# Order of VectorE's operations in a fused WKV and mixture-of-LoRA kernel

### What does this kernel compute?

```python
# x, ctx: [64, 256, 1024] f32; w, u: [1024]
def wkv(w, u, k, v):            # a scan over time, per channel
    def step(carry, kv_t):
        p, q, o = carry
        kt, vt = kv_t
        no = maximum(o, u + kt)
        A, E = exp(o - no), exp(u + kt - no)
        y = (A * p + E * vt) / (A * q + E)
        no2 = maximum(w + o, kt)
        A2, E2 = exp(w + o - no2), exp(kt - no2)
        return (A2 * p + E2 * vt, A2 * q + E2, no2), y
    ...
def ffn(x, W, gate_w, A, B):    # 8 experts of rank 16, the best 2 of each token
    out = x @ W.T
    probs = softmax(x @ gate_w.T)
    topk_w, topk_idx = top_k(probs, 2)
    topk_w = topk_w / sum(topk_w)
    wmat = einsum('tk,tke->te', topk_w, one_hot(topk_idx, 8)) * 16.0
    hw = einsum('th,erh->etr', x, A) * wmat.T[:, :, None]
    return out + einsum('etr,eor->to', hw, B)

x = x + wkv(w, u, layernorm(x), ctx)
x = x + ffn(layernorm(x), W, gate_w, A, B)
```

### Which lines change?

Three moves in VectorE's order.

In odd quarters `low_hw` goes from behind den to behind the scans of p. In the last quarter the two `low_x` of the next tile go from behind the transposes to ahead of them. The final addition of output half 0 goes from the start of the next quarter to between the two transposes of the quarter in which it is summed; that of half 1 stays at the start of the next quarter. No operation is added or left out, and no other engine's program changes.

```diff
-            def turn_in(b, q):
+            def turn_keys(b, q):
 
                 if q == 0:
                     wait(dve, e_moved[b.slot(2)], b.count_of_slot(MOVED, MOVED))
                 wait(dve, S["ek_ready"], b.count(PAIRS, q - 1))
                 turn(e_t, e_quad, b, q, S["e_turned"])
+
+            def turn_values(b, q):
+
                 if q == 0:
                     wait(dve, ctx_loaded[b.slot(2)], b.count_of_slot(16 * QUADS, 16 * QUADS))
                 wait(dve, S["ekv_ready"], b.count(PAIRS, q - 1))
...
                     if q == 0 and s.ago(3).real:
-                        evacuate(s.ago(3), 1, 0)
                         evacuate(s.ago(3), 1, 1)
                     if q == 2 and ffn.real:
-                        evacuate(ffn, 0, 0)
                         evacuate(ffn, 0, 1)
...
-                    if o == 1 and ffn.real:
-                        low_hw(ffn, j)
                     if s.real:
                         wait(dve, S["ekv_ready"], n)
                         sums(p_ps, ekv, q, S["p_ready"])
+                    if o == 1 and ffn.real:
+                        low_hw(ffn, j)
...
                     coming = (s, q + 1) if q < PAIRS - 1 else (s.ago(-1), 0)
-                    if coming[0].real and q != 1:
-                        turn_in(*coming)
+                    if q == 1 and s.ago(1).real:
+                        residual(s.ago(1), 0, 0)
+                        residual(s.ago(1), 0, 1)
+                    if q == 3 and s.ago(1).real:
+                        low_x(s.ago(1), 0, 0)
+                        low_x(s.ago(1), 0, 1)
+                    if coming[0].real:
+                        turn_keys(*coming)
+                    if o == 1 and ffn.real:
+                        evacuate(ffn, j, 0)
+                    if coming[0].real:
+                        turn_values(*coming)
                     if q == 0 and ffn.real:
                         low_x(ffn, 1, 0)
                         low_x(ffn, 1, 1)
-                    if q in (1, 2) and s.ago(1).real:
-                        residual(s.ago(1), q - 1, 0)
-                        residual(s.ago(1), q - 1, 1)
-                    if coming[0].real and q == 1:
-                        turn_in(*coming)
-                    if q == 3 and s.ago(1).real:
-                        low_x(s.ago(1), 0, 0)
-                        low_x(s.ago(1), 0, 1)
+                    if q == 2 and s.ago(1).real:
+                        residual(s.ago(1), 1, 0)
+                        residual(s.ago(1), 1, 1)
```

### Where does the old version spend its time?

The page is one execution under the profiler, slowest core; times in us unless marked ns, Lnnn a source line. Parts: engine busy times, 40 slices in busy tenths (PEclk is TensorE's granted clock), DMA queues, the critical chain, the costliest instruction groups (busy, mean ns, idle before and its releaser), DMA issues.

```text
span 2159.8 us, 42820 instructions
## 1 busy us (share of the span) xinstructions
PE 1957.1 (91%) x12250; PEld 1130.0 (52%) x12250; DVE 2023.5 (94%) x4664; ACT 1636.9 (76%) x3481; POOL 1008.2 (47%) x1032
## 2 busy tenths in 40 slices
PE   1399999999999999999999999999999999999999
PEld 1255555555555555555555555555555555555555
DVE  5889999999999999999999999999999999999993
ACT  3677787877877877787787788787787787778762
POOL 1444544454444544544544454445444454454440
PEclk9599999999999999999999999999999999999999
DMA  8334445445445445445445444544544544544511
GB/s 195 99 97 140 115 137 145 119 129 149 112 133 150 117 127 147 121 126 144 132 118 141 136 118 137 145 119 130 147 114 132 150 117 127 146 124 124 143 59 40
DMA packets 198217, 275.31 MB, mean 127 GB/s; under 512 B 33048, under 2 KB 164120, under 8 KB 198048
## 3 DMA queue, kind: packets, MB, share of 16 engines
q1 hardware_dynamic: 198048, 273.82, 46.5%
HBM read 139.50 MB, written 67.11 MB: 96 GB/s over the span
## 4 chain that ended last, share of the span: by engine, by line
DVE 49%; PE 22%; issue 15%; ACT 8%; SPq 3%; DMA 1%; DVEq 1%; ACTq 0%; POOL 0%; POOLq 0%
DVE p_ps L707 10%; DVE q_ps L707 7%; DVE xb L732 6%; DVE e_t L686 5%; DVE v_t L686 5%; DVE den L717 5%; PE out_ps L570 5%; PE out_ps L571 5%; PE out_ps L572 5%; ACT e_nat L419 3%; DVE x_parts L738 3%; PE yx_ps L546 3%; DVE num L717 3%; DVE xb L724 2%; PE hl_ps L554 2%
## 5 line engine op out<-in xcount | busy, mean ns | idle before, releaser
L570 PE MATMUL out_ps<-w_hi,x_parts 128*128 128x512 f16 x2048 | 777.3, 380 | 38.7 <-DVE xb L724 38.7
L571 PE MATMUL out_ps<-w_lo,x_parts 128*128 128x512 f16 x2048 | 776.6, 379 | 0.0
L572 PE MATMUL out_ps<-w_hi,x_parts 128*128 128x512 f16 x2048 | 776.4, 379 | 0.0
L352 POOL TENSOR_TENSOR ek<-e_t,grow 128x512 f32<-128x512 f32 x256 | 325.4, 1271 | 750.5 <-DVE e_t L686 750.5
L364 POOL TENSOR_TENSOR y_t<-num,den 128x510 f32<-128x510 f32 x256 | 324.7, 1268 | 292.6 <-ACT den L448 292.4
L357 POOL TENSOR_TENSOR ekv<-ek,v_t 128x512 f32<-128x512 f32 x256 | 326.5, 1275 | 22.2 <-POOL ek L352 3.3
L707 DVE TENSOR_TENSOR_SCAN q_ps<-own_ps,ek 128x255 f32<-128x255 f32 x512 | 324.4, 679 | 4.8 <-PE hl_ps L556 2.5
L572 PEld LDWEIGHTS out_ps<-w_hi,x_parts 128*128 128x128 f16 x2048 | 200.5, 98 | 242.0 <-issue 0.6
L707 DVE TENSOR_TENSOR_SCAN p_ps<-own_ps,ekv 128x255 f32<-128x255 f32 x512 | 322.8, 676 | 0.0
L570 PEld LDWEIGHTS out_ps<-w_hi,x_parts 128*128 128x128 f16 x2048 | 200.3, 98 | 211.2 <-DVE xb L724 49.5
L465 ACT ACTIVATE x_parts<-yx_ps 128x512 f16<-128x512 f32 x256 | 152.6, 596 | 203.4 <-PE yx_ps L546 203.4
(11 more groups left out here) (118 smaller groups left out, 3257.8 us busy)
## 6 DMA issues: line engine op xcount, KB each, us to landing
xb<-in_x_dram SPq DMA_DIRECT2D x128, 512.0 KB, 5.0
ctx_sb<-in_ctx_dram SPq DMA_DIRECT2D x256, 256.0 KB, 5.5
e_quad<-e_nat SPq DMA_DIRECT2D x1024, 64.0 KB, 2.0
out_dram<-xb SPq DMA_DIRECT2D x128, 512.0 KB, 2.9
xb<-in_L_ffn_W_dram SPq DMA_DIRECT2D x1, 2048.0 KB, 9.6
xn<-in_L_ffn_W_dram SPq DMA_DIRECT2D x1, 1024.0 KB, 5.9
x_parts<-in_L_ffn_W_dram SPq DMA_DIRECT2D x1, 1024.0 KB, 9.7
y_t<-in_L_ffn_A_dram SPq DMA_DIRECT2D x1, 512.0 KB
```

Source lines behind the costliest of these rows:

```text
L352: nc.gpsimd.tensor_tensor(ek[:, i], e_t[:, i], grow[:, 2 * q:2 * q + 2, :], ALU.mult).then_inc(S["ek_ready"], 1)
L570: nc.tensor.matmul(out_ps[o][:, :], x_hi[:, j, k, :], w_hi[:, k, at], start=(k == 0), stop=False)
L571: nc.tensor.matmul(out_ps[o][:, :], x_hi[:, j, k, :], w_lo[:, k, at], start=False, stop=False)
L572: nc.tensor.matmul(out_ps[o][:, :], x_lo[:, j, k, :], w_hi[:, k, at], start=False, stop=False)
```

### How fast was the old version?

| what | before |
|---|---|
| median of 3 runs | 2160.23 us (2159.28 to 2161.72) |
| the profiled execution | 2161.58 us, its span 2159.8 us |
| TensorE, matmul (PE) | 1957.1 us busy, 91% |
| VectorE (DVE) | 2023.5 us busy, 94% |
| ScalarE (ACT) | 1636.9 us busy, 76% |
| GpSimd (POOL) | 1008.2 us busy, 47% |
| granted TensorE clock | 0.986 of full speed |

### Faster or slower?

The kernel now needs 3.3% less time.

The kernel after took 2089.28 us (2088.19 to 2089.79, 4 runs), beside 2159.76 us for the kernel before on the same chip: ratio 0.9672, 95% interval 0.9655 to 0.9688, so 70.5 us less. The forecast was 2104 us, with a range of 2088 to 2136 us.

A forecast was written before the change was run, and what follows sets the result against it. The prediction took VectorE to bound the steady part: 2160 less 47 us (hole before the low part of hw) less 15 us (gap before num) gave 2098 us; with a few microseconds for new waits, 2104 us, range 2088 to 2136 us.

The forecast's parts named there:

- the earlier final addition: Half 0's final addition, one transpose earlier: takes back most of 0.63 us before TensorE's next main product; worth nothing by itself.
- VectorE bounds the steady part: Between 500 and 1800 us VectorE's instructions follow one another almost without idle time; a batch takes about 32.1 us.
- the hole in front of the low part of hw is worth 47 us: VectorE waits there for ScalarE's high part, 0.365 us each, two per batch, 128 in the kernel: 47 us lost.
- the gap in front of num is worth 15 us: num waits for its own scans; the low part of hw between them hides about 0.12 us, twice a batch: 15 us.
- the later place closes the hole: Scans of p (1.26 us) ahead of the low part of hw outlast its mean wait, so its hole should close.
- these two terms: The forecast's gains from moving the low part of hw: 47 us for its hole, 15 us for num's gap.
- the low parts of x ahead of the transposes are worth nothing by themselves: Moving them frees TensorE's projection from 1.19 us of waiting, but TensorE has slack, so no gain by itself.
- the securing of the first gain: TensorE's freed waiting lets ScalarE's chain start about 1 us earlier, making closure of the low part of hw's hole safe.
- Allowance for new waits: A few microseconds added for new short waits, taking the sum of 2098 us to the forecast 2104 us.
- a way to a slower kernel: Scans wait over 1 us per batch for GpSimd, low hw delays TensorE's last products: about 2180 us; slower 0.07.

### Why was the prediction right in direction, and where its steps missed?

The change took the kernel from 2159.76 to 2089.28 us, 70.5 us less; 2104 us had been forecast, 56 us less, so the time lies in the range of 2088 to 2136 us, 1.3 us from its lower end. That it lies there owes something to luck: 62 us were put on one move that brings 27 us alone and 17 us as the last of the three, and nothing on the move that brings 39 us alone.

**The main cause.** The kernel before was not bound by VectorE's work but by loops from batch to batch that pass through VectorE. One ran from the low parts of x over TensorE's start of the batch and ScalarE's split, normalization and high part of hw to VectorE's low part of hw, and from there through VectorE's program to the next low parts of x: TensorE's starts in the chain lie 32.11 us apart, as long as a batch took (32.10 us). Close behind it lay a second one, over ScalarE's exponentials, 16 transfers issued one by one (10.19 us) and the transposes of the keys, again to the low parts of x. Taking the low parts of x ahead of the transposes shortens the first loop, and the transposes, with the transfers they wait for, no longer stand between TensorE's starts: moved alone, they brought the kernel from 2159.3 to 2120.07 us, 39 us. The low part of hw, moved later, shortens the first loop and hides a gap; with both, and the final addition where it was, the kernel took 2098.82 us; the earlier final addition brought the last 9.5 us. Afterwards VectorE is 81% of the chain and idle for 0.26 us a batch instead of 1.01 us.

**Step: VectorE bounds the steady part.** This was only half true. VectorE was busy for 1258.95 of 1300 us, 97%, but what set the time of a batch was a loop in which VectorE's program is one part and TensorE's and ScalarE's the rest; the 1.01 us a batch in which VectorE was idle were what the loop was longer by, besides the lost overlap of the next step. The Trainium skill, Perfetto Trace Analysis, section Optimization Strategy, says to take the gaps on the engine that one optimizes and look for what ends each of them. The trace agrees: the gap that mattered was 29.6 us long in 1300 us, ended by ScalarE, and the chain behind it led round three engines.

**Step: the hole in front of the low part of hw is worth 47 us.** The sum was about right, but for a wrong reason and a little low. I had spread it over two operations a batch, 0.365 us each. In the trace of the kernel before (1000 to 1300 us) ScalarE's high part came 0.78 us late on average in the second quarter of a batch and 2.15 us early in the fourth, so it was one hole of 0.73 us a batch. An instruction that waits also loses its overlap with the one ahead, here some 0.08 us: from the start of den to the start of what follows it took 1.187 us before and 0.786 us after, twice a batch, 0.80 us a batch and 50 us in all.

**Step: the gap in front of num is worth 15 us.** Right. From the start of the scans to the start of the next instruction it took 1.300 us before and 1.177 us after, twice a batch: 0.25 us, 15 us in all. With the low part of hw alone put back into its old place, the kernel took 2106.55 us, 17 us more than after.

**Step: the later place closes the hole.** This step failed. The later place alone, in the kernel before, took it to 2133.59 us only, 27 us instead of the 62 us of these two terms: the hole went from the low part of hw to the transposes of the keys (20.1 us idle in 1300 us, ended by the transfers of the exponentials) and to the final addition (8.6 us). Eight of the sixteen transfers left out of that kernel brought it to 2087.28 us. And the place wasn't needed for the hole: in the kernel with the low part of hw back in its old place, the idle time in front of it was 0.0 us.

**Step: the low parts of x ahead of the transposes are worth nothing by themselves.** Wrong. TensorE has slack on average, but its start of a batch lay in the loop; this move alone gave 39 us. What I had called the securing of the first gain was most of it: the high part of hw came 0.40 us before the old place of the low part in the kernel after, against 0.78 us behind it before. The two moves nearly add up, as both shorten the path of the loops or VectorE's own sequence: 39 us and 27 us alone, 62 us together, and as the last of the three moves the later place is worth 17 us.

**Step: the earlier final addition.** It was given no worth and brought 9.5 us; TensorE's idle time before its main products went from 36.0 to 7.6 us in 1300 us. How those 9.5 us part among shorter waits of VectorE and better overlap of neighbours was not isolated. With that addition alone back in its old place TensorE waited up to 2.29 us for it, and behind two of these waits in 1300 us its granted clock fell to 0.50, so the clock can have a part in them.

**Allowance for new waits.** I had added 6 us, and had seen a way to a slower kernel: the scans waiting for GpSimd behind the later transpose of the keys, and TensorE's last products waiting for the low part of hw. VectorE's waits in front of the scans of q are 3.5 us over the whole run, and TensorE waited 1.2 us in 1300 us for the low part of hw, so that way didn't open. What remains between forecast and result, 71 us less 56 us, is in the main this allowance, the lost overlap in the hole (3 us), and small gains at other neighbours: the step behind the low parts of x fell from 1.260 to 1.197 us, once a batch, that from the cast to num from 0.172 to 0.144 us, twice a batch.

### What carries over to other kernels?

An engine that is 94% busy need not be the bound: follow the chain of waits for one full period, and if it comes back to the same instruction by way of several engines, with idle time on the busiest one, it is that loop that has to be shortened, and a move in it counts, also one that adds nothing to and takes nothing from the busiest engine. Ask of each closed wait which loop comes next; here the transfers were second, and closing only the visible hole gave 27 us where 62 us had been read from it. A move that helps TensorE in one order can hurt in another: the same earlier final addition gained 9.5 us with the low parts of x ahead of the transposes, and lost 125 us with them behind, by estimate 39 us of it through the longer loop and 88 us through the low clock that the longer idle stretches of TensorE brought.

### What did the runs show of the hardware?

- Sixteen transfers of 64 KB each, issued by one engine, took 10.19 us to issue, 0.64 us from one to the next, and 2.06 us from the last issue to its landing. Eight took 5.09 us. The Trainium skill, Perfetto Trace Analysis, section What "DMA-bound" means, calls a track that is solid with issues a bound of its own, beside that of the DMA engines. The trace agrees: this stretch was 20% of the chain of the kernel with the low part of hw moved alone, while the DMA engines were busy for 0.49 of the time.
- In the kernel with the low parts of x put back behind the transposes, TensorE sat idle for 2.24 us, resumed, and some 0.5 us later its matmuls slowed: the granted clock was 0.65 over the 2.3 us from the restart, then 0.50, the level of 1.2 GHz, and main products followed one another after 0.43 us instead of 0.22 us until 1.7 us later. Idle stretches of nearly the same length did not always do this: of 39 such stretches of 2.08 to 2.38 us in 1300 us, 33 were followed by a fall and six, of 2.10 to 2.20 us, were not. With the final addition alone put back, stretches of 2.29 and 2.02 us were followed by a fall; with the low part of hw moved alone, none of the stretches, up to 1.79 us long, was. The Trainium skill, TensorE: Matmul & The Clock Gate, section Part 1: The HAM clock gate, gives 1.2 GHz as the state of an idle TensorE, and the runs agree in that each fall came behind an idle stretch. Over 500 to 1800 us the granted clock was 0.96 in the kernel with the low parts of x put back, and TensorE's busy time a batch, 1215.74 us over 38.6 batches, was 31.5 us instead of 30.3 us before.
- Waits cost VectorE more than their idle time. The two instructions of den have records of 0.87 us together, and what follows without a wait starts 0.79 us after their start, some 0.08 us before the record ends; the low part of hw that waited started behind that end. Closing the hole saved 0.80 us a batch, where its idle time had been 0.73 us.
